# First block of x loaded as float32 by SyncE's queue and converted on chip

### What does this kernel compute?

```python
q = split_heads(x @ Wq.T + bq)
k = split_heads(x @ Wk.T + bk)
v = split_heads(x @ Wv.T + bv)
logits = jnp.einsum('bhld,hdf->bhlf', k, W0) - 0.5 * jnp.sum(k * k, axis=-1, keepdims=True)
alpha = jax.nn.softmax(logits.reshape(B, H, L * NF), axis=2)
...
x = _layernorm(x + _L0_attn_ref(...), axis=-1)
x = _layernorm(x + _L0_ffn_ref(...), axis=-1)
```

### What was edited?

The four pieces of the first block go from GpSimd's queue to SyncE's, ahead of the five constants. They land as float32 in `xf`, a view of `yt` (which is written again only in the next stage). ScalarE converts the first half of each piece to bf16 and VectorE the second half. TensorE waits for the conversion of each half in turn, in place of the load. GpSimd's queue has piece 0 of Wk first and `w0pb` next.

```diff
+        xf = yt.bitcast(F32)
...
+        x0_a = sem("x0_a")
+        x0_v = sem("x0_v")
...
                         if i == 0 and kc % 2 == 0:
-                            t.wait_ge(d_x0[kc // 2], 16)
+                            t.wait_ge(x0_a, kc // 2 + 1)
+                        elif i == 0:
+                            t.wait_ge(x0_v, kc // 2 + 1)
...
         def _(a):
             a.preload_act_table_set("natural_log_exp_and_others")
+            for i in range(4):
+                a.wait_ge(d_x0[i], 16)
+                a.activation(xt[:, i * 1024:i * 1024 + 512], xf[:, i * 1024:i * 1024 + 512],
+                             AF.Identity, bias=0.0, scale=1.0).then_inc(x0_a, 1)
             a.wait_ge(d_const, 80)
...
             v.memset(nring[:], 0.0).then_inc(v_nz, 1)
+            for i in range(4):
+                v.wait_ge(d_x0[i], 16)
+                v.tensor_copy(xt[:, i * 1024 + 512:i * 1024 + 1024],
+                              xf[:, i * 1024 + 512:i * 1024 + 1024]).then_inc(x0_v, 1)
...
         def _(sp):
+            for i in range(4):
+                sp.dma_start(xf[:, i * 1024:(i + 1) * 1024], xT[:, i * 1024:(i + 1) * 1024]
+                             ).then_inc(d_x0[i], 16)
             for dst, ext in ((smallsb, smalls), (onesf_s, onesf), (blk1_s, blk1),
                              (pidx_s, pidx), (eidx_s, eidx)):
...
             g.dma_start(w1[:, 0:1024], wk[:, 0:1024]).then_inc(d_wk[0], 16)
-            for i in range(4):
-                g.dma_start(xt[:, i * 1024:(i + 1) * 1024], xT[:, i * 1024:(i + 1) * 1024]
-                            ).then_inc(d_x0[i], 16)
             g.dma_start(w0pb[:], w0pair).then_inc(d_w0, 16)
```

### What does the profiler show before the change?

One profiled execution on the slowest core, in us unless ns is written; L12 is line 12 of the kernel. 1 busy time (PEld: TensorE's weight loads), 2 busy tenths in 40 slices (PEclk: granted clock), 3 DMA queues, 4 the chain that ended last, 5 costly groups with the idle time before them and its releaser, 6 DMA issues.

```text
span 403.7 us, 7016 instructions; the slowest of 8 cores (399.2 to 403.7 us)
## 1 busy us (share of the span) xinstructions
PE 364.3 (90%) x2219; PEld 185.5 (46%) x2219; DVE 244.0 (60%) x467; ACT 205.7 (51%) x373; POOL 93.3 (23%) x103
## 2 busy tenths in 40 slices
PE   0499999989999999989999999999999979499990
PEld 0055555544544556445555555555454534134440
DVE  0246787872011325886777889989787940267764
ACT  1035555551111113467878888888863302147765
POOL 8500000000000000257555454645420042000000
PEclk9999999998999999999999999999999999759996
DMA  7999999999700003800000000000000019424544
GB/s 88 161 168 167 166 162 168 172 166 175 132 2 2 1 2 58 152 2 1 2 0 2 2 1 2 0 2 2 1 2 0 2 26 152 84 91 176 202 194 172
DMA packets 9381, 30.88 MB, mean 76 GB/s; under 512 B 1409, under 2 KB 2049, under 8 KB 8450
## 3 DMA queue, kind: packets, MB, share of 16 engines
q0 software_dynamic: 6320, 21.83, 34.1%
q1 hardware_dynamic: 3026, 8.61, 5.5%
HBM read 43.88 MB, written 8.39 MB: 129 GB/s over the span
## 4 chain that ended last, share of the span: by engine, by line
PE 73%; DVE 9%; DMA 7%; issue 4%; ACT 3%; POOL 2%; POOLq 0%; DVEq 0%; ACTq 0%
PE pb L356 14%; PE pb L328 14%; PE pb L488 14%; PE pb L465 11%; PE pb L445 6%; DMA w<-convb,expidx 4%; DMA w<-wk 4%; PE pb L342 2%; PE pb L344 2%; PE pb L509 2%; PE pb L521 2%; PE pb L478 2%; DVE lnst L952 1%; DVE lnst L953 1%; DVE yt L818 1%
## 5 line engine op out<-in xcount | busy, mean ns | idle before, releaser
L328 PE MATMUL pb<-xt,w 128*128 128x512 bf16 x256 | 64.3, 394 | 15.9 <-DMA xt<-xT 14.2
L445 PE MATMUL pb<-w,xt 128*128 128x512 bf16 x256 | 60.4, 385 | 0.5 <-ACT yt L696 0.4
L488 PE MATMUL pb<-gt,ekr 128*128 128x512 bf16 x256 | 60.5, 379 | 0.0
L465 PE MATMUL pb<-w,xt 128*128 128x512 bf16 x256 | 60.1, 379 | 0.0
L356 PE MATMUL pb<-ekr,xr 128*128 128x512 bf16 x256 | 58.6, 386 | 0.9 <-ACT ekr L605 0.9
L600 ACT ACTIVATE kring<-pb,smallsb 128x512 bf16<-128x512 f32 x32 | 22.0, 687 | 50.8 <-PE pb L328 50.8
L1005 POOL TENSOR_TENSOR ekr<-ekr,mx 128x512 f32<-128x512 f32 x32 | 33.3, 1041 | 55.7 <-DVE mx L856 55.7
L328 PEld LDWEIGHTS pb<-xt,w 128*128 128x128 bf16 x256 | 23.8, 99 | 42.3 <-issue 21.0
L445 PEld LDWEIGHTS pb<-w,xt 128*128 128x128 bf16 x256 | 25.0, 99 | 32.1 <-issue 4.1
L1010 POOL TENSOR_TENSOR ekr<-ekr,kring 128x512 bf16<-128x512 bf16 x32 | 37.0, 1157 | 8.1 <-ACT kring L635 8.1
L356 PEld LDWEIGHTS pb<-ekr,xr 128*128 128x128 bf16 x256 | 25.0, 100 | 30.1 <-issue 3.3
(11 more groups left out here) (141 smaller groups left out, 519.4 us busy)
## 6 DMA issues: line engine op xcount, KB each, us to landing
out<-yt SPq DMA_DIRECT2D x16, 512.0 KB, 2.7
xr<-xtok POOLq DMA_DIRECT2D x4, 1024.0 KB, 54.4
xt<-xT POOLq DMA_DIRECT2D x3, 1024.0 KB, 33.2
w<-wk POOLq DMA_DIRECT2D x8, 256.0 KB, 17.4
w<-wq POOLq DMA_DIRECT2D x1, 2048.0 KB, 75.0
w<-wv POOLq DMA_DIRECT2D x1, 2048.0 KB, 86.9
w<-wo POOLq DMA_DIRECT2D x1, 2048.0 KB, 97.6
w<-wbase POOLq DMA_DIRECT2D x1, 2048.0 KB, 15.1
```

The lines of the kernel that those rows point to most:

```text
L328: mm = t.matmul(pb[i % 2][:, 0:512], w1[:, c * 1024 + kc * 128:c * 1024 + kc * 128 + 128], xt[:, ltb * 4096 + kc * 512:ltb * 4096 + kc * 5 ...
L445: mm = t.matmul(bank[:, 0:512], x2t(lt, kc), w2[:, wb:wb + 512], start=(kc == 0), stop=(alone and kc == C - 1))
L465: mm = t.matmul(pb[n % 2][:, 0:512], x2t(lt, kc), w1[:, wb:wb + 512], start=(kc == 0), stop=(kc == C - 1))
L488: mm = t.matmul(pb[5 + half][:, 0:512], phi(2 * lt + c // 4)[:, (c % 4) * 128:(c % 4) * 128 + 128], gt[:, c * 1024 + half * 512:c * 1024 + ...
```

### What were the times without the change?

| what | value |
|---|---|
| median of 3 runs | 405.37 us (405.05 to 406.31) |
| profiled execution, its own time | 405.55 us |
| span of the slowest core in it | 403.7 us |
| TensorE busy | 364.3 us (90%) |
| VectorE, ScalarE, GpSimd busy | 244.0, 205.7, 93.3 us |
| software queue (GpSimd's loads) | 21.83 MB, 34.1% of 16 engines' span |
| hardware queue (SyncE's) | 8.61 MB, 5.5% of 16 engines' span |

### What was predicted before the run?

It took TensorE, waiting for loads in the first 20 us, as the limit, then the next block of x: 1.2 us plus 1 to 2 us plus 0.7 us slack, given as about 2.8 us sooner, hence 402.6 us (400.8 to 405.2).

### Did it help?

The kernel now needs 1.1% more time.

The changed kernel takes 410.11 us (median of 4 runs, 409.6 to 411.06), and the kernel before 405.84 us beside it. The ratio is 1.0108, with a 95% interval of 1.0086 to 1.0131: about 4.3 us slower. The spans of the eight cores went from 399.2 to 403.7 us up to 406.2 to 409.5 us, so every core became slower. The profile after is of core 2, the profile before of core 1; each is the slowest of its execution.

What follows compares the result with a forecast made beforehand.

Steps and rivals of the forecast that it cites:

- this very way to be slower: First eviction: constants follow 2.1 MB in one queue, land near 23 us instead of 12; time 408 us; slower 0.10.
- its terms, 1.2 plus 1 to 2 plus 0.7 us: First block: 1.2 us less DMA time, 1 to 2 us from the first slice's hole, 0.7 us slack of x's next block.
- 6.6 us of DMA time go and 5.4 us come: First block of x: 1.05 MB leave the software queue, 2.1 MB enter the hardware queue; about 1.2 us less.
- two queues starting together fill part of the hole in the first slice: First slice of loads: 88 GB/s against some 165 later; two queues starting together gain 1 to 2 us.
- TensorE could be dense some 4 us sooner: Second group of matmuls: the second piece of Wk no longer stands behind x, so TensorE is dense some 4 us sooner.
- the next block of x then binds: Second block of x: lands near 36.5 us, only 0.7 us ahead of its use, and so limits the gain.
- the sign of its landing: Second block of x: its landing was to gain 1.2 us plus 1 to 2 us, so come sooner.

### Why was the prediction wrong?

**The main cause.** The change puts 2.1 MB of x ahead of five small constants in SyncE's queue, and the first eviction and VectorE's first work wait for all five. The last one lands at 25.4 us instead of 12.1. TensorE, whose first two groups were done at 20.9 us, stops for 7.1 us, and the next group runs at 1.2 GHz (3.62 us, against 1.89 for the same work at the full clock). The third group starts at 28.77 us instead of 24.00, and the fourth at 33.04 instead of 26.17. With the loads unchanged and only the wait narrowed to the one constant that holds the bias, the kernel took 406.35 us beside 407.15 us for the kernel before, ratio 0.9968 (0.9951 to 0.9985): the loss of 1.08% is gone. In the mean of the cores the next stage began at 98.4 us with the change and at 92.8 with the wait narrowed, against 91.9 before. With the constants delayed alone, and x loaded as before, it took 416.41 us, with a stop of 11.4 us.

**What the forecast said, and the step that failed.** It gave 402.6 us, 400.8 to 405.2, with 0.70 for faster; 410.11 us was measured. It had named this very way to be slower, with a landing near 23 us and 408 us, but as an exception with a chance of 0.10 instead of as a term of the sum. That was the failing step. It was priced by bytes, at half of the engines: a landing at 23 us instead of the 25.4 measured, and a first square 3 us late, where it came at 27.4 us instead of 19.1 and the third group 4.8 us late. The bytes of the constants are nothing, 209 KB, and yet they took 8.7 us from the first landing to the last, 1.5 to 3.3 us each. The trace of the kernel before already showed it:

```profile
smallsb<-smalls SPq DMA_DIRECT2D x1, 76.0 KB, 2.0
onesf_s<-onesf SPq DMA_DIRECT2D x1, 64.0 KB, 3.1
blk_s<-blk SPq DMA_DIRECT2D x1, 64.0 KB, 6.5
...
pidx_s<-pidx SPq DMA_DIRECT2D x1, 0.5 KB, 8.0
eidx_s<-eidx SPq DMA_DIRECT2D x1, 4.0 KB, 9.2
```

With their issues added (1.06, 1.50, 1.97, 2.43 and 2.90 us) the five landed there at 3.1, 4.6, 8.5, 10.4 and 12.1 us, in a hardware queue with nothing else in it. An estimate from these rows would have been x's landing plus some 9 us for the constants behind it: the last piece of x let TensorE start at 17.2 us in the kernel before, and 17 plus 9 is 26.

The sum was also off in itself: its terms, 1.2 plus 1 to 2 plus 0.7 us, add up to 2.9 to 3.9 us and not to 2.8. As the points below show, the first two were not there.

**Why each small constant takes so long.** With GpSimd's loads behind piece 0 of Wk, `w0pb` and `negmask` held back until the constants were there, the last constant landed at 17.6 us instead of 25.4, 1.3 us after the last piece of x. The filled software queue makes the difference of 7.8 us. The Trainium skill, "DMA: Bandwidth & Descriptors", section "Queues, rings and completion order", says that each DMA engine goes in turn between the queues that have work, a packet at a time. The runs agree with it in so far as a load of 0.5 KB took 16.8 us from issue to landing beside the filled queue and 11.9 us with it held back; how long a turn lasts no run here measured, and the 4.0 us that the five still took from the first landing to the last (13.6 to 17.6 us) are not explained.

**"6.6 us of DMA time go and 5.4 us come" was mis-sized.** By this the move to the other queue was to save 1.2 us of the engines' time. The price of the hardware queue, 2.6 us per MB, was an average over the whole span, most of which is the stores of the output. Here are the queues over the first 120 us, with packets, MB and share of the engines' time, first in the kernel before:

```profile
q0 software_dynamic: 5168, 17.11, 90.9%
q1 hardware_dynamic: 720, 0.21, 1.1%
```

and in the kernel after:

```profile
q0 software_dynamic: 4592, 16.06, 83.9%
q1 hardware_dynamic: 1296, 2.31, 7.8%
```

Of 120 us, the software queue falls from 109.1 to 100.7 us and the hardware queue rises from 1.3 to 9.4 us: 8.4 us go and 8.1 come. A float32 load cost 3.9 us per MB here (8.1 us for 2.1 MB), not 2.6. Next to nothing is saved (0.3 us), and the 1.2 us of gain were not there.

**That two queues starting together fill part of the hole in the first slice, for 1 to 2 us, was wrong too.** In the first 20 us the kernel before moved 124 GB/s and the kernel after 179, that is 2.48 and 3.58 MB. Less the 1.05 MB by which x is wider as float32, the latter is 2.53 MB: the same elements in the same time.

**That TensorE could be dense some 4 us sooner was wrong, it seems for the same reason.** The second piece of Wk no longer stands behind x in its queue, but it still let TensorE start the second group only at 18.97 us (19.58 us with the wait narrowed), against 19.91. The order within one queue had changed, but not the work that the engines had to do first; no run tests this reading alone.

**That the next block of x then binds was right, with the sign of its landing wrong.** With the wait narrowed, TensorE stood 1.79 us for the second block of x and used it at 39.01 us; the kernel before used it at 37.16 us without a wait. It was to come 2 to 3 us sooner and came at least 1.8 us later. So the change, even with its damage undone, doesn't bring the front forward: the next stage then began at 92.8 us in the mean of the cores, against 91.9 before. This 0.9 us came back at the border to that stage (below): the work behind its first 32 matmuls began at 100.2 us in the mean of the cores, against 100.1 before. Where the 0.3% came from that this version is faster isn't shown.

**Given back.** On the slowest core of each profiled execution the next stage starts at 99.41 us instead of 92.28, 7.1 us late. Then 1.6 us come back at once: its first 32 matmuls took 8.66 us before, when the granted clock fell to 0.53 between 92 and 94 us, and 7.07 us after, when it stayed at 1.00. That leaves 5.5 us, and the two executions took 405.55 and 411.06 us, 5.5 us apart; the medians are 4.3 us apart because this execution is the longest of the four. The fall of the clock came on six of the eight cores of the kernel before (8.7 us for the 32 matmuls), on none with the change, and on two with the wait narrowed. By these figures the change would have cost more if the kernel before had not had it.

### What carries over to other kernels?

When a queue gets a large load ahead of small ones, ask who waits for the small ones, and price them from their landings in a trace with a busy second queue, here some 2 us each, and not by bytes. Give the one constant that the first work needs a semaphore of its own, so that it doesn't wait for its neighbours. Moving a load to another queue changed who came first, but saved nothing here, where the engines were busy with both; take the price of a load from loads, never from an average with stores in it.

### What did the runs show of the hardware that was not expected?

- 0.5 KB and 4 KB loads took 16.8 and 18.2 us from issue to landing behind 2.1 MB and beside a filled software queue, and 11.9 and 11.1 us when that queue was held back behind its first three loads.
- The same four float32 pieces landed by 16.1 us when they were the first in SyncE's queue, and by 28.5 us when five constants of 209 KB in all went first. Their issues began 2.3 us later (3.40 instead of 1.06 us) and they landed 12 us later. From 3.34 us on GpSimd issued its other loads beside them; whether that is the reason no run tests.
- A float32 load of 2.1 MB took as much DMA time (8.1 us) as the same elements loaded with conversion into 1.05 MB (8.4 us).
- At the border to the next stage, TensorE's granted clock fell to 0.53 in the kernel before and stayed at 1.00 in the one after, on the slowest cores, though TensorE was busy for 1.22 us of the 3.41 us ahead of it before and for 1.23 of 3.41 after. No run here shows why.
